# Pooling rows loaded as f32 and added in pairs before the pooling products

**Profile.** One profiled execution on the slowest core, in us unless ns is written; L12 is line 12 of the kernel. 1 busy time (PEld: TensorE's weight loads), 2 busy tenths in 40 slices (PEclk: granted clock), 3 DMA queues, 4 the chain that ended last, 5 costly groups with the idle time before them and its releaser, 6 DMA issues. The chain is left out here.

```text
span 1491.1 us, 23210 instructions; the slowest of 8 cores (1445.0 to 1491.1 us)
## 1 busy us (share of the span) xinstructions
PE 1136.7 (76%) x6255; PEld 515.6 (35%) x6255; DVE 744.5 (50%) x1772; ACT 557.8 (37%) x1311; POOL 270.6 (18%) x306
## 2 busy tenths in 40 slices
PE   5688789888464554876977999958999995649774
PEld 2333333333131122332333444424555553213331
DVE  4036666767572625363744565412333331228887
ACT  3326356474342141534344111124555552201222
POOL 3011011111002012010112002012222221073420
PEclk9799999999555776987999999979999998778996
DMA  9989989797708987474776999498777679899995
GB/s 149 159 112 143 116 141 137 128 127 130 107 2 184 183 174 138 105 167 114 156 169 128 167 180 188 111 249 269 231 235 234 234 217 187 268 306 312 324 327 197
DMA packets 139961, 268.50 MB, mean 180 GB/s; under 512 B 23792, under 2 KB 77808, under 8 KB 138816
## 3 DMA queue, kind: packets, MB, share of 16 engines
q0 software_dynamic: 61728, 141.26, 54.0%
q1 hardware_dynamic: 78112, 125.74, 28.5%
HBM read 275.84 MB, written 91.75 MB: 247 GB/s over the span
## 5 line engine op out<-in xcount | busy, mean ns | idle before, releaser
L1547 PE MATMUL ps<-sdw,hsr 128*128 128x512 bf16 x512 | 128.1, 411 | 42.6 <-issue 23.0
L1475 PE MATMUL ps<-wxs,xT 128*128 x632 | 155.2, 390 | 3.4 <-DMA wxs<-wb_sp 2.4
L475 ACT ACTIVATE p_b<-ps_sc,mn_sb 128x128 bf16<-128x128 f32 x256 | 91.6, 363 | 148.4 <-DVE mn_sb L558 148.1
L286 PE MATMUL ps_pr<-xfm,qkvw 128*128 128x512 bf16 x512 | 127.4, 399 | 5.1 <-DMA qkvw<-qkv_w 5.1
L1321 POOL DMA_INDIRECT xr<-y1b_sp,tok x79 | 74.8, 947 | 282.5 <-PE tr L1484 216.1
L1795 DVE TENSOR_TENSOR h<-sg,ps 128x256 bf16<-128x256 bf16 x79 | 33.3, 421 | 167.9 <-ACT sg L1571 129.0
L1475 PE MATMUL ps<-wxs,hT 128*128 x316 | 86.8, 400 | 38.0 <-DVE yb L1809 35.2
L232 POOL DMA_DIRECT2D ring<-x_all x64 | 45.0, 706 | 296.0 <-PE ps_pool L279 284.9
L1547 PEld LDWEIGHTS ps<-sdw,hsr 128*128 128x128 bf16 x512 | 52.3, 104 | 118.8 <-issue 69.3
L555 DVE COPY_PREDICATED ps_sc<-pick,ps_sc 128x256 f32<-128x256 uint32 x128 | 54.5, 426 | 72.6 <-PE ps_sc L352 72.5
L1584 ACT COPY yb<-ps 128x512 f32<-128x512 f32 x79 | 46.3, 586 | 112.9 <-DMA ys_sp<-yb 73.9
(11 more groups left out here) (227 smaller groups left out, 1899.7 us busy)
## 6 DMA issues: line engine op xcount, KB each, us to landing
ys_sp<-yb SPq DMA_DIRECT2D x79, 512.0 KB
ring<-x_all POOLq DMA_DIRECT2D x64, 512.0 KB, 10.4
wb_sp<-wx_in POOLq DMA_DIRECT2D x16, 768.0 KB, 8.0
wxs<-wx_in POOLq DMA_DIRECT2D x12, 768.0 KB, 42.5
xres<-x_own SPq DMA_DIRECT2D x16, 512.0 KB, 8.4
y_sp<-y1f SPq DMA_DIRECT2D x16, 512.0 KB, 7.0
hsr<-hs_sp SPq DMA_DIRECT2D x16, 512.0 KB
y1r<-y_sp SPq DMA_DIRECT2D x16, 512.0 KB
```

The costliest lines, as they stand in the source:

```text
L286: i = e.matmul(out, lhs(kk), rhs(kk), start=(kk == 0), stop=(kk == 7))
L475: a = e.activation(out=p_b[:, G % 2, hh * 128:(hh + 1) * 128], in_=ps_sc[G % 2][:, hh * 256 + 128:hh * 256 + 256], func=AF.Exp, bias=mn_sb ...
L1475: m = e.matmul(out, x, wxs[at // 512][:, bass.DynSlice(off, 512)], start=start, stop=stop)
L1547: m = e.matmul(psd[T % 2][nh][:], hsr[:, T % 4, c, :], sdw[:, c, nh * 512:(nh + 1) * 512], start=(c == 0), stop=(c == 15))
```

**Starting point.**

- time, median of 3 (lowest to highest): 1485.58 us (1478.28 to 1487.65)
- the profiled execution: time: 1492.6 us
- the profiled execution: span of the slowest core (5): 1491.1 us
- spans of the 8 cores: 1445.0 to 1491.1 us
- TensorE busy: 1136.7 us, 76%
- VectorE busy: 744.5 us, 50%
- ScalarE busy: 557.8 us, 37%
- GpSimd busy: 270.6 us, 18%
- part with the change: attention: to about 450 us of the span

**Reference program.**

```python
chunk = -(-S // min(LATENT_TOKENS, S))          # 256 rows of x to a latent
nlat = S // chunk                               # 64 latents
pooled = x.reshape(B, nlat, chunk, D).mean(axis=2)
...
rkv = pooled @ rkv_w + rkv_b
```

**Modification.** The two blocks loaded together are now neighbours (2j and 2j+1) and belong to one latent. SyncE loads them as f32 without a cast, into a ring of 3 buffers of twice the size. GpSimd adds the two blocks into a bf16 buffer (two of them), and TensorE pools the sum with two products of 512 columns instead of four. The pairs are spread as 18, 18, 18 and 6 over the four slots with attention, instead of 16, 16, 16 and 12, after the first 4. SyncE's transposes and stores now stand at fixed pairs of its loop. pickA and pooledlm now lie in buffers that are free at their time.

```diff
-RN = 4
+RN = 3
...
-    ring = S("ring", [128, RN, 2, 1024], BF16)
+    ring = S("ring", [128, RN, 2, 1024], F32)
+    pair_sum = S("pair_sum", [128, 2, 1024], BF16)
...
+    def pairs_beside(G):
+
+        done = lambda n: 4 + (18 * n // 32 if n < 96 else 54 + min(6, (n - 96) // 2))
+        return range(done(G), done(G + 1))
...
         e.memset(t["epsv"][:], 1e-5).then_inc(k.s_eps, 1)
-        for c in range(4):
-            if c < 3:
-                if c == 0:
-                    e.wait_ge(x0_mm, 10)
-                else:
-                    e.wait_ge(s_xfm[c % 2], 64 * ((c + 1) // 2))
-                e.dma_start(out=xown[:], in_=R3(d["x_own"][(c + 1) * 512:(c + 2) * 512, :])
-                            ).then_inc(s_xown, 16)
-            if c == 3:
+
+        def own_rows(c):
+            e.dma_start(out=xown[:], in_=R3(d["x_own"][c * 512:(c + 1) * 512, :])).then_inc(s_xown, 16)
+
+        def add_pair(j):
+            e.wait_ge(s_ring[j % RN], 16 * (j // RN + 1))
+            if j >= 2:
+                e.wait_ge(pool_mm, j - 1)
+            e.tensor_tensor(out=pair_sum[:, j % 2, :], in0=ring[:, j % RN, 0, :], in1=ring[:, j % RN, 1, :],
+                            op=OP.add).then_inc(pair_ok, 1)
+
+        e.wait_ge(x0_mm, 10)
+        own_rows(1)
+        e.wait_ge(s_xfm[1], 64)
+        own_rows(2)
+        for j in range(64):
+            if j == 6:
+                e.wait_ge(s_xfm[0], 64)
+                own_rows(3)
+            if j == 31:
                 e.wait_ge(s_xfm[1], 128)
                 e.dma_start(out=rkvw, in_=R3(d["rkv_w"])).then_inc(k.s_rkvw, 16)
                 e.dma_start(out=t["routerw"][:], in_=R3(d["router_wT"])).then_inc(k.s_routerw, 16)
-            for j in range(0 if c == 0 else 16 * c - 8 + RN, 64 if c == 3 else 16 * c + 8 + RN):
-                if j >= RN:
-                    e.wait_ge(pool_mm, j - RN + 1)
-                e.dma_start(out=ring[:, j % RN], in_=R3(d["x_all"])[:, j:j + 65:64, :]
-                            ).then_inc(s_ring[j % RN], 16)
+            add_pair(j)
...
+        def pair(j):
+            if j >= RN:
+                e.wait_ge(pair_ok, j - RN + 1)
+            e.dma_start(out=ring[:, j % RN], in_=R3(d["x_all"])[:, 2 * j:2 * j + 2, :]
+                        ).then_inc(s_ring[j % RN], 16)
+
         turn(1)
-        turn(2)
-        store(0)
-        turn(3)
-        for c in range(1, 4):
-            store(c)
+        e.wait_ge(s_rqw, 16)
+        for j in range(64):
+            if j == 5:
+                turn(2)
+            if j == 28:
+                store(0)
+                turn(3)
+            if j == 46:
+                store(1)
+            if j == 63:
+                store(2)
+            pair(j)
+        store(3)
...
         def pool_pair(j):
-            e.wait_ge(s_ring[j % RN], 16 * (j // RN + 1))
-            m0 = (j // 2) % 32
-            for h in range(2):
-                for b in range(2):
-                    o = 64 * h + 32 * b
-                    m = e.matmul(ps_pool[o:o + 32, :], zpool[:, 32 - m0:64 - m0],
-                                 ring[:, j % RN, h, b * 512:(b + 1) * 512], start=(j == 0), stop=(j == 63))
+            e.wait_ge(pair_ok, j + 1)
+            h, m0 = divmod(j, 32)
+            for b in range(2):
+                o = 64 * h + 32 * b
+                m = e.matmul(ps_pool[o:o + 32, :], zpool[:, 32 - m0:64 - m0],
+                             pair_sum[:, j % 2, b * 512:(b + 1) * 512], start=(m0 == 0), stop=(m0 == 31))
             m.then_inc(pool_mm, 1)
...
-                elif slot < 4 and i % 2 == 1 and i < 32:
-                    pool_pair(4 + 16 * (slot - 1) + i // 2)
-                elif slot == 4 and i < 12:
-                    pool_pair(52 + i)
+                elif i < 32:
+                    for j in pairs_beside(32 * c + i):
+                        pool_pair(j)
```

More of the change, by code:

```diff
@@ L46 @@
 CONSTS_LATE = [("vbrep", [128, 1024]), ("rvb", [128, 256])]
-CONSTS_GE0 = [("zpool", [128, 64]), ("maskA0B", [128, 512]), ("sides", [128, 256]), ("pickA", [128, 128])]
+CONSTS_GE0 = [("zpool", [128, 64]), ("maskA0B", [128, 512]), ("sides", [128, 256])]
 class Kern:
@@ L100 @@
 CST_ALL = 16 * (len(CONSTS_SP) + len(CONSTS_SP0))
-GEC_ALL = 16 * (len(CONSTS_GE) + len(CONSTS_GE0))
+GEC_ALL = 16 * (len(CONSTS_GE) + len(CONSTS_GE0) + 1)
 Y1ST_ALL = 16 * 8
@@ L157, in phase0 @@
     local_sb = S("local_sb", [128, 8, 512], BF16)
-    ring = S("ring", [128, RN, 2, 1024], BF16)
+    ring = S("ring", [128, RN, 2, 1024], F32)
+    pair_sum = S("pair_sum", [128, 2, 1024], BF16)
+    pickA = v_sb[1][:, 0, 0:128]
     p_b = S("p_b", [128, 2, 256], BF16)
@@ L164, in phase0 @@
     rvv = S("rvv", [128, 4, 2], F32)
-    pooledlm = S("pooledlm", [128, 512], BF16)
+    pooledlm = q_sb[0][:, 0, :]
     ps_pool = PS("ps_pool", [128, 512], F32)
@@ L182, in phase0 @@
     tail_cp = k.sem("tail_cp")
-    pool_mm, plm = k.sem("pool_mm"), k.sem("plm")
+    pool_mm, plm, pair_ok = k.sem("pool_mm"), k.sem("plm"), k.sem("pair_ok")
     sc_mm, mx, ex, nm = (k.sem(n) for n in ("sc_mm", "mx", "ex", "nm"))
@@ L215, in gpsimd_p0 @@
             e.dma_start(out=t[nm_][:], in_=d[nm_ + "_in"]).then_inc(k.s_gec, 16)
+        e.dma_start(out=pickA, in_=d["pickA_in"]).then_inc(k.s_gec, 16)
         e.memset(t["epsv"][:], 1e-5).then_inc(k.s_eps, 1)
-        for c in range(4):
-            if c < 3:
-                if c == 0:
-                    e.wait_ge(x0_mm, 10)
-                else:
-                    e.wait_ge(s_xfm[c % 2], 64 * ((c + 1) // 2))
-                e.dma_start(out=xown[:], in_=R3(d["x_own"][(c + 1) * 512:(c + 2) * 512, :])
-                            ).then_inc(s_xown, 16)
-            if c == 3:
+        def own_rows(c):
[15 more added lines that the diff above has]
+            if j == 31:
                 e.wait_ge(s_xfm[1], 128)
@@ L594, in vector_p0 @@
                 e.wait_ge(k.s_gec, GEC_ALL)
-                e.tensor_copy(out=t["pick"][:], in_=t["pickA"][:])
+                e.tensor_copy(out=t["pick"][:], in_=pickA)
                 e.drain()
@@ L610, in vector_p0 @@
                     e.wait_ge(pool_mm, 64)
-                    e.tensor_copy(out=pooledlm[:], in_=ps_pool[:]).then_inc(plm, 1)
+                    e.tensor_copy(out=pooledlm, in_=ps_pool[:]).then_inc(plm, 1)
                 if slot == 4 and i == 16:
```

**Predicted.** TensorE was taken to set the pace in attention's first three chunks, and to wait on softmax and pooling rows in the fourth. 14 + 22 - 12 - 8 - 2 = 14 us off gave 1471 us, range 1448 to 1497.

**After the run.** Slower: a run takes 3.2% more time than it did.

The kernel takes 1535.78 us (median; 1530.25 to 1555.54) against 1486.19 us before, a ratio of 1.0325 with a 95% interval of 1.0285 to 1.0366. In the profiled execution (1534.11 us) the cores' spans go from 1480.0 to 1532.6 us. One of the four timed executions, at 1555.54 us, had the four cores of one die at a TensorE clock of 0.83 and is left out of the ratio.

A forecast was written before the change was run, and what follows sets the result against it.

The forecast's parts named there:

- The way to the slower side that the prediction named: SyncE's shared order: turns and stores each starve ring or ScalarE 10 to 15 us, about 1500 us; slower by over 1%: 0.17.
- The add is off the path, GpSimd's traffic beside VectorE may cost 2 us.: During attention: 64 GpSimd adds, 151 us, fit beside about 300 us; their traffic beside VectorE may cost 2 us.
- Half of the products, 14 us of TensorE.: Pooling on TensorE: removing half of the 256 products, 28.4 us in all, saves 14 us.
- 22 of the 27.5 us of waiting for ring rows go.: Pooling on TensorE: with 6 pairs instead of 12 left for the fourth chunk, 22 of 27.5 us waiting goes.
- The load stays about as long.: Ring loads: about 3.8 us per 512 KB pair with cast, an estimated 3.5 us per 1 MB uncast.
- The turns cost 12 us, the stores 8.: SyncE's shared order: two turns in the loop stall perhaps 6 us each, the first two stores some 4 us each.
- The lower clock.: TensorE in attention: clock read as 1.00 in the first three chunks, 0.53 in the fourth; no term for a change.
- the forecast's waits: Attention: 22 us less waiting for ring rows, against 12 for turns, 8 for stores and 2 for GpSimd's traffic.
- Its net gain of 14 us: Whole kernel: 14 + 22 - 12 - 8 - 2 = 14 us off, all in attention; what follows unchanged, starting earlier.

**Why the prediction was wrong.**

It forecast 1471 us, faster; measured are 1535.78 us, 3.25% slower. The main cause is that GpSimd's adds hold up VectorE's scaling of the attention probabilities by their sums, an instruction of the form tensor_scalar from SBUF to SBUF. With the adds cut from 1024 to 32 columns and all else as changed, the kernel took 1485.35 us, a ratio of 1.0013 to before; with the adds alone put beside the kernel before, whose loads and products stayed, it took 1554.61 us. The way to the slower side that the prediction named, stalls from SyncE's common order of loads, turns and stores, was not it: all of that order was still there at 1485.35 us.

- **"The add is off the path, GpSimd's traffic beside VectorE may cost 2 us."** This step failed. The add's length was right (forecast 2352 ns, measured 2345 ns) and nobody waited long for its result (11.4 us of TensorE). But each of VectorE's bf16 tensor_scalar instructions that begins while an add runs, 109 of 256 on the profiled core, ends only after it: the longest took 2379 ns where the median is 254 ns, and the 256 of them took 104.7 us instead of 53.8. TensorE's wait for the probabilities that come out of this chain went from 5.2 to 51.5 us, and the time rose by 50 us. With the adds alone beside the kernel before the scalings took 77 us more, and the time rose by 70 us. With the adds in eighths the longest was 569 ns and the kernel took 1501.63 us. With the scaling in a form that also writes its sum, none was held (340 to 349 ns) and the kernel took 1495.3 us with the full adds. This fits the Trainium skill, "SBUF — State Buffer", section "Who interferes with whom": VectorE and GpSimd arbitrate for one pair of ports as an exclusive lock for a whole instruction, which tensor_scalar can need in its two-port mode and its form with an accumulator output does not. The traces agree on both, with 2379 ns and 349 ns as the longest, and also in that the reciprocals (155 ns) and the maxima, which read PSUM, TensorE's output memory (425 ns), kept their times beside an add. Where GpSimd's instructions follow one another without a gap, a held one waited in some cases for several of them, 4603 ns with whole adds and load issues, 5587 ns with adds in eighths.
- **"Half of the products, 14 us of TensorE."** This step failed too. It took 28.4 us over 256 products as if they followed each other; at 440 ns each, the mean that the same row gives, they would have been 113 us, so they overlapped. Four products into different 32-column parts took 0.40 us together and two take 0.39 us. The pooling's busy time went from 28.4 to 27.2 us; halving the products alone in the kernel before gave a ratio of 1.0016 (0.9978 to 1.0054). The Trainium skill, "TensorEngine Tiling (Array Packing)", section "Key Properties", says that tiles work independently and can run in parallel, which these durations agree with.
- **"22 of the 27.5 us of waiting for ring rows go."** TensorE's wait for the pooling operand fell to 11.4 us, so 16 us went; this term was 6 us too large. What is left lies in the start of the second slot. SyncE issued the first ring load at 77.9 us, behind the first turn, where GpSimd had issued it at 46.4 us before, and the loads met DMA engines that were full (share 0.98 to 1.00). The third and the fourth pair landed at 97.9 and 102.2 us, 18.8 and 14.3 us after their issue; each was added in 2.3 us, and TensorE waited 4.6 and 4.0 us for the two sums. The other 2.8 us fell at the sixth pair, whose load stands behind a turn.
- **"The load stays about as long."** In the median it got shorter: 1024 KB land in 6.1 us where 512 KB took 10.4, and the DMA share from 100 to 450 us fell from 0.85 to 0.67. The first twelve took 7.0 to 18.8 us, while the engines were full or nearly so.
- **"The turns cost 12 us, the stores 8."** The stores did make ScalarE wait, as forecast, but little of it reached the time. ScalarE waited 13.5 us for two stores (6.8 us at most), but with the stores issued by ScalarE the kernel took 1530.27 us, not measurably less. A cost of the turns alone was not isolated. With the adds cut down, TensorE's waits for pooling operands and for ScalarE's copies of the values come to 16.3 + 45.7 = 62.0 us, before to 27.5 + 38.4 = 65.9 us. So 11 us were gained at the pooling operand and 7 lost at the values, about 4 in all, where the forecast's waits came to nothing in all (22 less 12, 8 and 2). Its net gain of 14 us was that of the halved products, which were not to be had, which accounts for this kernel being no faster than before. That the 7 us are due to the late stores is read from the trace (ScalarE's wait for a store is 8.6 us there) and not isolated.
- **The lower clock.** The forecast took the clock as it was.
**The sign was in the trace before.** After attention, behind the stretches that the prediction read, GpSimd already added 128x1024 f32 tiles, and a VectorE subtraction of two tiles in SBUF ran beside two of these adds (first VectorE's group, then GpSimd's and VectorE's timelines):

```profile
L1116 DVE TENSOR_TENSOR d_bf<-localre,remote x32: 410/418/2564, 481.2 to 744.1; 128x512 bf16<-128x512 bf16 x32
```

```profile
563.14 2.52 POOL L730 TENSOR_TENSOR xres<-xres,outbrep 128x1024 f32<-128x1024 f32 x1 [3.52 <-DMA xres<-x_own]
```

```profile
563.38 2.90 DVE L1116 TENSOR_TENSOR d_bf<-localre,remote 128x512 bf16<-128x512 bf16 x2
```

The first of the two took 2564 ns where the median is 418 ns, and ended at 565.94 us, after the add at 565.66. The scaling itself was held there too, by GpSimd's short DMA issues: its longest, 601 ns, ended at 301.49 us, 0.02 us after the issue of a load that ran from 300.58 to 301.47. So the hold was there to be read, at up to the length of an add; 2 us for all 64 adds did not allow for it.

**What to carry to other kernels.**

Before work goes to an idle GpSimd, list what VectorE does beside it by form. A tensor_scalar from SBUF to SBUF, and after attention a tensor_tensor of two tiles in SBUF, waited here for the end of a GpSimd instruction, so one long add cost up to its full length on a VectorE that is close to the path, while GpSimd's own idle share looked harmless. The longest instruction of a group against its median shows it in a trace where the two engines already meet. If the work must be there, two things took more than half of the loss back: short instructions (1501.63 us) and a form of VectorE's instruction that is not held (1495.3 us). Neither made the kernel faster than before (ratios 1.0144 and 1.007), and short instructions without gaps between them can still hold for several of them. And before products are counted as saved, divide the group's busy time by its count and compare it with the mean of one: where the first is a quarter of the second, they run side by side and halving them frees nothing.

**What the runs showed of the hardware.**

- The hold was one-sided here: the 64 adds of the profiled core took 2331 to 2406 ns, whatever VectorE did beside them, and VectorE's scaling took up to 2379 ns. It can last longer than one add: with the adds beside the kernel before, 1904 ns each, the longest scaling took 4603 ns, through two adds and the two load issues between and behind them; with the adds in eighths, 457 ns each, a tensor_scalar of two columns took 4734 ns.
- Not only adds hold: in the kernel before, some scalings that met a DMA issue of GpSimd (0.7 to 0.9 us) took longer, up to 601 ns instead of 253.
- A VectorE tensor_tensor of two SBUF tiles (418 ns in the median) took 2564 ns beside a GpSimd add.
- A GpSimd add of 128 columns takes 457 ns, one of 32 columns 252 ns, one of 1024 columns 2345 ns: eight pieces cost 65 us more over the kernel than 64 whole ones, and the kernel is still 34 us faster with them.
- Loads of f32 without a cast, issued by SyncE, landed twice the bytes in 59% of the time (6.1 against 10.4 us, medians). The queue, the cast and the number of buffers changed together, so the price of each is open.
- Four products with 32 columns of weights each, into different 32-partition parts of PSUM, are over in 0.40 us together, two in 0.39 us, one in 0.39 us (clock 1.00).
